# Third layer's experts on tokens sorted by expert; GpSimd's share of the delta rule cut

**Profiler page.** One profiled execution on the slowest core, in us unless ns is written; L12 is line 12 of the kernel. 1 busy time (PEld: TensorE's weight loads), 2 busy tenths in 40 slices (PEclk: granted clock), 3 DMA queues, 4 the chain that ended last, 5 costly groups with the idle time before them and its releaser, 6 DMA issues. The chain is left out here.

```text
span 4549.1 us, 94867 instructions
## 1 busy us (share of the span) xinstructions
PE 2967.7 (65%) x37223; PEld 2078.8 (46%) x37223; DVE 2544.8 (56%) x4450; ACT 1380.2 (30%) x2961; POOL 1150.9 (25%) x1967
## 2 busy tenths in 40 slices
PE   1375547778665999951792588867997135537685
PEld 1165236666425888851781322224554012216674
DVE  2445488887545555555122466643333789975553
ACT  2241312222331222220440355543443111114342
POOL 4030333434102444422223122210000046510210
PEclk9675778989887999975996788878998567766677
DMA  1230344444002000000880000000000022201100
GB/s 31 64 92 19 126 126 105 114 103 112 9 14 72 0 0 0 0 2 17 273 285 25 14 17 17 17 15 21 21 14 3 2 94 95 106 5 39 38 6 16
DMA packets 270042, 242.26 MB, mean 53 GB/s; under 512 B 126476, under 2 KB 230868, under 8 KB 265428
## 3 DMA queue, kind: packets, MB, share of 16 engines
q1 hardware_dynamic: 263156, 225.50, 17.1%
q0 software_dynamic: 6656, 13.64, 0.9%
HBM read 183.95 MB, written 55.12 MB: 53 GB/s over the span
## 5 line engine op out<-in xcount | busy, mean ns | idle before, releaser
L3132 POOL TENSOR_TENSOR s_ms_fed<-l3a_dtu,s_ms_bn 128x2048 f32<-128x2048 f32 x32 | 206.6, 6458 | 795.5 <-DMA s_ms_cn<-bc_scratch 664.1
L3195 PE MATMUL p_ms_py<-s_ms_state,ident_sb 128*128 128x512 f32 x256 | 187.9, 902 | 268.3 <-DVE s_ms_state L3176 268.3
L1956 PE MATMUL p_ls_pz<-s_ls_parts,s_ls_U 128*128 128x48 bf16 x7680 | 295.3, 184 | 3.5 <-DVE s_ls_parts L2107 3.5
L3173 DVE TENSOR_TENSOR_SCAN s_ms_state<-s_ms_decay,s_ms_fed 128x2048 f32<-128x2048 f32 x32 | 270.2, 8444 | 8.9 <-POOL s_ms_fed L3132 7.8
L2675 ACT ACTIVATE s_l2a_e<-p_l2a_pa 128x1024 f32<-128x1024 f32 x256 | 247.8, 1020 | 79.6 <-PE p_l2a_pa L2612 75.4
L1956 PEld LDWEIGHTS p_ls_pz<-s_ls_parts,s_ls_U 128*128 128x128 bf16 x7680 | 245.5, 96 | 9.2 <-DVE s_ls_parts L2107 3.9
L3195 PEld LDWEIGHTS p_ms_py<-s_ms_state,ident_sb 128*128 128x128 f32 x256 | 72.6, 298 | 384.3 <-DVE s_ms_state L3176 296.6
L2626 PE MATMUL p_l2a_pn<-s_l2a_e,s_l2a_columns 128*32 128x512 f32 x1024 | 160.0, 702 | 81.5 <-DVE s_l2a_sums L2757 80.2
L2079 DVE TENSOR_REDUCE s_ls_sums<-p_ls_pz 128x128 f32<-128x384 f32 (+1 forms) x256 | 116.6, 456 | 143.5 <-PE p_ls_pz L1956 142.9
L2697 POOL TENSOR_TENSOR s_l2a_spread<-s_l2a_query,s_l2a_hot 128x2048 f32<-128x2048 f32 x32 | 115.5, 3632 | 298.1 <-DVE s_l2a_query L2720 298.1
L2612 PE MATMUL p_l2a_pa<-s_l2a_spread,s_l2a_keys 32*128 32x512 f32 x1024 | 182.8, 711 | 4.5 <-ACT s_l2a_e L2675 2.9
(11 more groups left out here) (790 smaller groups left out, 7417.4 us busy)
## 6 DMA issues: line engine op xcount, KB each, us to landing
s_e_weights<-L1f_experts SPq DMA_DIRECT2D x96, 514.0 KB, 5.0
s_ms_bn<-bc_scratch SPq DMA_DIRECT2D x16, 1024.0 KB, 4.6
s_ms_cn<-bc_scratch SPq DMA_DIRECT2D x16, 1024.0 KB, 6.5
rel_scratch<-s_pos_padded SPq DMA_DIRECT2D x16, 516.0 KB, 4.8
s_l0a_pos<-rel_scratch SPq DMA_DIRECT2D x16, 512.0 KB, 4.8
qk_scratch<-s_dp_qk SPq DMA_DIRECT2D x16, 512.0 KB, 2.9
s_dm_near<-qk_scratch SPq DMA_DIRECT2D x16, 512.0 KB, 5.1
s_dm_steps<-decay_scratch SPq DMA_DIRECT2D x32, 256.0 KB, 4.5
```

The lines of the kernel that those rows point to most:

```text
L1956: mm = pe.matmul(pz[l][q][:, c * 3 * B:(c + 1) * 3 * B], w(c), x, start=False, stop=(i == len(terms) - 1), skip_group_check=True)
L3132: pool.tensor_tensor(fed[c][:], dtu[:, c, :], bn[p][:], ALU.mult).then_inc(fed_ready[c], 1)
L3173: dve.tensor_tensor_scan(state[c][:], decay[c][:], fed[c][:], 0.0, ALU.mult, ALU.add)\
L3195: mm = pe.matmul(py[c][:, part], core.ident[:], state[c][:, part], start=first, stop=True, skip_group_check=True)
```

**Old kernel.**

- median of 3 runs: 4559.99 us (4543.19 to 4560.36)
- profiled execution: time, span: 4551.02 us, 4549.1 us
- busy in the span: PE, DVE, ACT, POOL: 2967.7, 2544.8, 1380.2, 1150.9 us
- mean granted TensorE clock: 0.804 of full speed

**Computes.**

```python
def step(S, x):                       # first layer: per token, 8 heads, 4 memories
    qt, kt, vt, bt, gt = x
    S = S * jnp.exp(gt)[..., None, None]
    kv = jnp.einsum('bhk,ebhkv->ebhv', kt, S)
    delta = (vt[None] - kv) * bt[..., None]
    S = S + kt[None, :, :, :, None] * delta[..., None, :]
    ot = jnp.einsum('bhk,ebhkv->ebhv', qt * scale, S)
    return (S, ot)
```

```python
vals, idx = jax.lax.top_k(logits, TOPK)              # third layer, TOPK 2, E 8, width 512
scores = jax.nn.softmax(vals, axis=-1)
...
i_max = assign.reshape(b, t, TOPK).max(axis=-1)
for i in range(E):
    yi = jax.nn.gelu(x @ W2[i] * (x @ W1[i]), approximate=False) @ W3[i]
    y = jnp.where((i_max == i)[..., None], yi, y)
expert_outputs = jnp.where(token_mask[..., None] > 0, y[:, :, None, :], x[:, :, None, :])
return jnp.einsum('btkD,btk->btD', expert_outputs, scores)
```

**Change tried.** The third layer's router now also computes, for each token, a slot in an order sorted by expert, each expert's share padded to whole tiles of 128, and for each of 23 tiles its owner. `experts8` scatters the tokens into these slots in DRAM by indirect DMAs (one for each block), takes each tile through its owner's weights, which are loaded for each tile (six sets in flight), stores the outputs and gathers them back by indirect DMAs, weighs them once and adds them to the residual. In the delta rule the factor beta is no longer multiplied in on GpSimd (`strict_beta`, `Db`): VectorE takes it as a broadcast operand for `NT`, and ScalarE applies it as a scale when it copies `delta`, in four instructions in place of one. The four block products for `Z` become one over a zero-filled `raw`, and the turn of `Zb` into `Xb` moves from GpSimd to ScalarE.

```diff
                 def blocks_back(b):
                     g = b // 2
                     if b >= 2:
-                        sp.wait_ge(diag_ready, 4 * (b - 1))
+                        sp.wait_ge(diag_ready, b - 1)
                         sp.wait_ge(z_made, b - 1)
+                    else:
+                        sp.wait_ge(cleared, b + 1)
                     for k in range(4):
-                        sp.dma_start(raw[b % 2][HALF * k:HALF * k + HALF], core.z_scratch[g, group_at(g, b, k)]
+                        sp.dma_start(raw[b % 2][HALF * k:HALF * k + HALF, :, HALF * (k % 2):HALF * (k % 2) + HALF], core.z_scratch[g, group_at(g, b, k)]
                                      .rearrange("m (s t) -> s m t", t=HALF)).then_inc(z_in[b % 2], 16)
...
                     act.wait_ge(d_made, n + 1)
                     if n >= 2:
                         act.wait_ge(o_made, n - 1)
-                    act.activation(delta[c % 2][:].rearrange("p a e -> p (a e)"), pk[:, W:2 * W], ACT.Copy)\
-                        .then_inc(d_ready, 1)
+                    for a in range(PAIRS):
+                        share = beta_neg[:, b * NPC + a * NCH + c:b * NPC + a * NCH + c + 1]
+                        last_one = act.activation(delta[c % 2][:, a, :], pk[:, W + a * HV:W + (a + 1) * HV], ACT.Copy,
+                                                  scale=share)
+                    last_one.then_inc(d_ready, 1)
...
                     b, bl, be = i, i + 1, i + AHEAD
+                    g = (i + 2) // 2
+                    if i % 2 == 0 and 0 <= g < B // 2:
+                        act.wait_ge(solved, g + 1)
+                        if g:
+                            act.wait_ge(z_out, 32 * g)
+                        act.activation(Xb[:], Zb[g % 2][:].rearrange("p s t -> p t s"), ACT.Copy).then_inc(xb_ready, 1)
                     if b in there:
                         take_rest(b, 0)
...
-                    pool.memset(Z[k][:], 0.0).then_inc(cleared, 1)
-                pool.wait_ge(cleared, 2)
-                pool.wait_ge(const_in, 32)
-                for i in range(FIRST, END):
-                    bl, be = i + 1, i + AHEAD
-                    g = (i + 2) // 2
-                    if i % 2 == 0 and 0 <= g < B // 2:
-                        pool.wait_ge(solved, g + 1)
-                        if g:
-                            pool.wait_ge(z_out, 32 * g)
-                        pool.tensor_copy(Xb[:], Zb[g % 2][:].rearrange("p s t -> p t s")).then_inc(xb_ready, 1)
-                    if be in there:
-                        if be:
-                            pool.wait_ge(nt_ready, 2 * be)
-                        pool.tensor_tensor(strict_beta[:], over_mid(strict[:], NPC), over_last(
-                            scal_beta[:, be * NPC:(be + 1) * NPC], CH), ALU.mult).then_inc(sb_ready, 1)
-                    if bl in there:
-                        pool.wait_ge(scanned, 4 * bl + 4)
-                        if bl:
-                            pool.wait_ge(w_ready, 2 * bl)
-                            pool.wait_ge(cols_ready, 2 * bl)
-                        pool.tensor_tensor(Db[:], D[:], over_last(beta_neg[:, bl * NPC:(bl + 1) * NPC], CH), ALU.mult)\
-                            .then_inc(db_ready, 1)
-                        pool.wait_ge(z_in[bl % 2], 96 * (bl // 2) + 96)
-                        pool.wait_ge(db_ready, bl + 1)
-                        if bl >= 2:
-                            pool.wait_ge(d_made, NCH * (bl - 1))
-                        for q in range(2):
-                            for k, side, cols in ((2 * q, low(q), slice(0, HALF)), (2 * q + 1, high(q), slice(HALF, CH))):
-                                if bl or k:
-                                    pool.wait_ge(diag_ready, 4 * bl + k)
-                                pool.tensor_tensor(Z[bl % 2][side, :, cols], raw[bl % 2][side], D[side, :, cols], ALU.mult)\
-                                    .then_inc(diag_ready, 1)
-                        pool.wait_ge(diag_ready, 4 * bl + 4)
-                        pool.wait_ge(kq_made, 2 * bl + 2)
-                        pool.wait_ge(reach_in, 32 * bl + 32)
-                        pool.tensor_tensor(kT[bl % 2][:], kT[bl % 2][:], reach[:], ALU.mult).then_inc(k_scaled, 1)
-                        pool.tensor_tensor(qT[bl % 2][:], qT[bl % 2][:], reach[:], ALU.mult).then_inc(q_scaled, 1)
+                    pool.memset(raw[k][:], 0.0).then_inc(cleared, 1)
+                for bl in there:
+                    pool.wait_ge(scanned, 4 * bl + 4)
+                    pool.wait_ge(z_in[bl % 2], 96 * (bl // 2) + 96)
+                    if bl >= 2:
+                        pool.wait_ge(d_made, NCH * (bl - 1))
+                    pool.tensor_tensor(Z[bl % 2][:], raw[bl % 2][:], D[:], ALU.mult).then_inc(diag_ready, 1)
+                    pool.wait_ge(kq_made, 2 * bl + 2)
+                    pool.wait_ge(reach_in, 32 * bl + 32)
+                    pool.tensor_tensor(kT[bl % 2][:], kT[bl % 2][:], reach[:], ALU.mult).then_inc(k_scaled, 1)
+                    pool.tensor_tensor(qT[bl % 2][:], qT[bl % 2][:], reach[:], ALU.mult).then_inc(q_scaled, 1)
...
-                    dve.tensor_tensor(weights[b % 2][:, part_], F[m][:].rearrange("p (n t) -> p n t", t=CH), Db[:, part_],
+                    dve.tensor_tensor(weights[b % 2][:, part_], F[m][:].rearrange("p (n t) -> p n t", t=CH), D[:, part_],
                                       ALU.mult).then_inc(w_ready, 1)
...
-                    dve.wait_ge(sb_ready, b + 1)
                     if b:
                         dve.wait_ge(blk_out[(b - 1) % 2], 64 * ((b - 1) // 2) + 64)
                         dve.wait_ge(corner_ready, 2 * b)
                     part_ = slice(m * NPC // 2, (m + 1) * NPC // 2)
                     dve.tensor_tensor(NT[:, part_], F[2 + m][:].rearrange("p (n t) -> p n t", t=CH),
-                                      strict_beta[:, part_], ALU.mult).then_inc(nt_ready, 1)
+                                      over_last(scal_beta[:, b * NPC + m * NPC // 2:b * NPC + (m + 1) * NPC // 2], CH), ALU.mult).then_inc(nt_ready, 1)
...
+TILES8 = B + E2 - 1
+ROW8 = 3 * F1 * P
+
+
+def router8(nc, core, d, u, uT, slot, share, rest_share, owner):
...
+                pe.wait_ge(chosen, 1)
+                both = mine[:].rearrange("p b e -> p (b e)")
+                pe.matmul(pp[:, 0:B * E2], upto[:], both, start=True, stop=True)
+                pe.matmul(pp[:, B * E2:2 * B * E2], ones[:], both, start=True, stop=True).then_inc(prefixed, 1)
...
-                link(dve.tensor_tensor(dst, u, over_last(s1[:], D), ALU.mult))
...
+                dve.wait_ge(prefixed, 1)
+                link(dve.tensor_copy(here[:].rearrange("p e b -> p b e"), pp[:, B * E2:2 * B * E2].rearrange(
+                    "p (b e) -> p b e", e=E2)))
+                link(dve.tensor_tensor_scan(until_b[:].rearrange("p e b -> p (e b)"), going[:].rearrange("p e b -> p (e b)"),
+                                            here[:].rearrange("p e b -> p (e b)"), 0.0, ALU.mult, ALU.add))
+                link(dve.tensor_tensor(over[:], until_b[:, :, B - 1:B].to_broadcast([P, E2, B]), over_mid(starts[:], E2),
+                                       ALU.is_gt))
+                link(dve.tensor_reduce(tiles[:], over[:], AX.X, ALU.add))
+                link(dve.tensor_tensor_scan(until[:], one_row[:], tiles[:], 0.0, ALU.mult, ALU.add))
+                link(dve.tensor_tensor(past[:], over_last(number[:], E2), over_mid(until[0:1, :], TILES8), ALU.is_ge))
+                link(dve.tensor_reduce(owner_f[:], past[:], AX.X, ALU.add))
+                link(dve.tensor_scalar(owner_f[:], owner_f[:], float(E2 - 1), None, ALU.min))
+                link(dve.tensor_copy(owner, owner_f[:]))
+                link(dve.tensor_tensor(base[:], until[:], tiles[:], ALU.subtract))
+                link(dve.tensor_scalar(base[:], base[:], float(P), -1.0, ALU.mult, ALU.add))
+                link(dve.tensor_tensor(until_b[:], until_b[:], here[:], ALU.subtract))
+                link(dve.tensor_tensor(until_b[:], until_b[:], over_last(base[:], B), ALU.add))
+                link(dve.tensor_tensor(place[:], pp[:, 0:B * E2].rearrange("p (b e) -> p b e", e=E2),
+                                       until_b[:].rearrange("p e b -> p b e"), ALU.add))
+                link(dve.tensor_tensor(place[:], place[:], mine[:], ALU.mult))
+                link(dve.tensor_reduce(slot_f[:], place[:], AX.X, ALU.add))
+                link(dve.tensor_copy(slot, slot_f[:]))
...
+def experts8(nc, core, d, u, slot, share, rest_share, owner, y, dst):
+    SETS = 6
+        def ring(n, shape, k):
+            return [s.sb(f"{n}{i}", shape) for i in range(k)]
+        weights, rows, outs = ring("weights", [P, ROW8], SETS), ring("rows", [P, D], SETS), ring("outs", [P, D], 4)
+        xT, left, prod, mid = (ring(n, shape, 2) for n, shape in (
+            ("xT", [P, P]), ("left", [P, BANK]), ("prod", [P, BANK]), ("mid", [P, BANK])))
```

(166 more changed lines are left out.)

122 lines of the change are left out of this document (31 added, 91 removed).

**Predicted.** TensorE was taken to bound the third layer's experts and VectorE the delta rule. From 4560 us, minus 237 for the experts, plus 10 for the delta rule, it forecast 4333 us, range 4275 to 4395.

**After the run.** The edit saved 6.7% of the run time.

| | before | after |
|---|---|---|
| median | 4560.17 us (4 runs) | 4253.91 us (4244.89 to 4259.65, 4 runs) |
| ratio to before, with 95% interval | | 0.9334 (0.9319 to 0.9349) |
| profiled execution: span | 4549.1 us | 4243.1 us |
| granted TensorE clock | 0.804 | 0.798 |

A forecast was written before the change was run, and what follows sets the result against it.

The forecast's parts named there:

- the third layer's experts: Third layer's experts: about 405 us on the path before, 168 us after the change, so the stage saves about 237 us.
- The price of the sort: Third layer's experts: two serial strings of 16 indirect DMAs, 20 us each, plus some 5 us each for landing, loads, last steps.
- The tile and router terms: Third layer: 23 tiles at 4.5 us, 104 us, 4 us to fill; some 30 small VectorE router steps, about 10 us.
- The router's 30 steps: Third layer's router: some 30 small VectorE steps for the sort add about 10 us.
- the strings: Third layer's experts: two serial strings of 16 indirect DMAs, each DMA 0.96 us plus 0.30 us gap, 20 us a string.
- bound by VectorE, whose work stays the same, so GpSimd's relief buys little: Delta rule: VectorE sets its time with unchanged work, so taking work off GpSimd gains little; stage taken as 10 us slower.
- 10 us of loss: Delta rule: the whole changed stage was taken to become 10 us slower.
- The four copies of delta: Delta rule, ScalarE: one 0.38 us copy becomes four of 0.2 us, 64 times; about 28 us if nothing hides it.
- The rival of a slower end: Tiles serial at half clock, experts save only 110 us, delta rule loses 28 and 109.8 us: 4588 us; chance of slower 0.01.

**Why the prediction was wrong in size, and where it was right.**

The direction was right (faster, 0.97) and the size was not: 227 us were forecast, 306 were measured.

**The main cause of the outcome is the third layer's experts, and there the forecast held.** With the change to the experts alone the kernel ran at 0.9466 (0.9449 to 0.9483) of the time before, 244 us less of 4563, and the traces show 247 us less in that part; the forecast for it was 237 us. VectorE's busy and idle times had been added up to read the old stage, 405 us; from the last step of the old router to the residual's sum the trace has 403.9 us. TensorE was busy for 357 of the old loop's 394 us, and the sort leaves it 23 tiles of one expert each in place of 8 experts over 16 blocks, 128 such tiles' worth: TensorE's loop takes 97 us in place of 394, at a granted clock of 0.97 against 0.95 (both near the upper level, 2.4 GHz). The price of the sort came out as read from an indirect DMA elsewhere in the kernel before (0.96 us and a gap of 0.30): 27 us from the router's end to the first transpose, and 26 us from the last tile to the end of the sum, 25 each forecast; most of the 3 us more is that the first two indirect DMAs of the scatter took 2.55 and 1.94 us.

**The tile and router terms were slightly too large.** 4.5 us a tile and 4 us to fill were estimated, 108 us; a tile takes 4.03 us in steady state and all 23 take 97. The router's 30 steps were put at 10 us and took 5. The step that was mis-sized is the price of a product: 293 ns a record had been taken as 293 ns a product, but each product has two records that overlap, and four products of a tile pass in 1.06 to 1.16 us, under 0.3 us each; the waits between them are 0.43 and 0.31 us. The profile before had it: 132.8 us busy for the 1024 records of 512 down products, 0.26 us a product. The two terms together are 16 us too large; the strings, 3 us longer than forecast, and some 3 us at the stage's ends leave 10 us.

**The step that failed was "bound by VectorE, whose work stays the same, so GpSimd's relief buys little".** The number of VectorE's instructions in the delta rule stayed the same; their time did not. With the change to the delta rule taken back alone, the kernel ran at 0.9466 of the time before in place of 0.9334: this part gave about 60 us (52.7 between the two traces) where 10 us of loss were forecast, and that is most of the 79 us by which the forecast of 4333 us missed 4254. A VectorE instruction that reads two tiles in SBUF and meets a GpSimd instruction that reads SBUF and began before it lasts about as long as that one still runs: an elimination step of 0.42 us took 2.47 us beside a GpSimd product of 2.46 us, and one scan took 2.40 us against 0.68 on average after the change. Before the change GpSimd was busy for 243 us in this stage and 153 us of VectorE's busy time were such stretch; after it 118 and 67 us. Of what went, some 40 us had been beside GpSimd's block products for Z (64 of them, now 16 larger ones), 36 us beside its two multiplications with beta and 12 us beside its turn of Zb; 53 of the 67 us that stay are beside the scaling of kT and qT. Two runs show that this is the cause. Dead GpSimd multiplications, 62 us in all, which nobody waits for, put into the changed kernel, brought it from 0.9334 to 0.9443 (0.9427 to 0.9460) of the time before; dead memsets of 61 us at the same place, which read nothing, left it at 0.9335 (0.9318 to 0.9351). Side by side the two took 4311 and 4259 us. Shorter chains of waits through GpSimd are not needed for the gain: dead work left the chains as they were and cost nearly all of it. No run gave the chains back without the reads, so a few us of theirs are not ruled out. TensorE's granted clock in the stage rose from 0.87 to 0.91 with the change and was 0.86 with the dead multiplications; what part of the gain passes through it was not tested.

The Trainium skill's page "SBUF — State Buffer", section "Who interferes with whom", states that a VectorE instruction with two SBUF inputs contends with a GpSimd instruction that reads SBUF, not with one that only writes it. The traces agree, with 51 us between the dead multiplications and the memsets. The same page's section "Summary: rules for kernel authors" adds that the second of the two to issue waits until the first has finished. The traces agree for VectorE as the second, which it was in all 114 stretches of over 0.2 us before the change.

**It could have been read from the rows before.** The elimination (VectorE's solving of the delta rule's triangular systems) has two lines, a product and a difference, both `TENSOR_TENSOR` on the same shapes, and with shapes kept apart the groups by line of the kernel before (columns: line, engine, op, tiles, shapes, count, busy us, mean ns, idle before) show for 128x255:

```profile
L1595 DVE TENSOR_TENSOR s_dm_Zb<-s_dm_Zb,s_dm_part 128x255 f32<-128x255 f32 x16 | 17.8, 1115 | 0.6
...
L1592 DVE TENSOR_TENSOR s_dm_part<-s_dm_blocks,s_dm_Zb 128x255 f32<-128x255 f32 x16 | 6.6, 413 | 0.3
```

Two means, 413 and 1115 ns, for one shape on the same engine suggest that something outside the instruction lengthens it. The second mean hides two values: nine of the sixteen took 0.42 us and seven 2.00. This row alone did not get better: after the change its mean is 1316 ns, since seven of its steps still meet a GpSimd product, which is now 2.46 us long. GpSimd's busy time on its own, and what VectorE waited for in the rows of waits (1.0 us for GpSimd in the whole stage), both hid it: a stretched instruction shows as busy, not as waiting.

**What was given back.** VectorE's stretch fell by 88 us and the stage by 52.7, since VectorE's idle time grew by 35 us. About half of that, 18 us, is a longer wait for the elimination's next blocks to come back from DRAM (19.1 to 37.1 us). From the end of one elimination to the first step of the next, with that load in between, are 6.1 to 7.1 us before and 6.1 to 6.8 after; the four scans that VectorE runs in this gap went from 5.8 to 2.7 us. Their stretch had been hidden behind the load, so taking it away bought nothing there. Nor is a faster elimination the reason: with the dead multiplications, where the elimination is slower and these scans are as short, the wait is 36.5 us. The four copies of delta, put at 0.8 us a chunk and measured at 0.93, for which 28 us at most were feared, cost about 13 us of the stage when compared with a single copy, as waits of VectorE for TensorE (132.5 against 119.9 us); in the whole time this is 7 us, within the intervals. These two are nearly all of the 35 us.

**The rival of a slower end did not happen.** It had the tiles run one after another at half clock and ScalarE lose 109.8 us in waits for the elimination. ScalarE's turn of Zb does wait for the elimination as GpSimd's did, but ScalarE shows an idle time of only 0.2 us before its eight turns: its earlier work lasted until 0.3 to 1.8 us behind the elimination's end. The granted clock in the tile loop did not fall to half; it was 0.97.

About 6 us of the gain lie outside both stages and are left open.

**What to carry to other kernels.**

Where VectorE bounds a stage and GpSimd works beside it, compare VectorE's records of the same shape with each other before calling GpSimd off the path: what GpSimd reads in that time can be VectorE's time, one instruction of VectorE for each of GpSimd's. Taking work off GpSimd then pays although nothing waits for it, but only where VectorE's shorter instructions do not end in a wait for something else: of 88 us of stretch that went, some 17 were given back at once to one load. And where each token needs one of eight experts, the price of sorting (two strings of indirect DMAs at 1.26 us a block, and one set of weights loaded for each tile) is to be set against the TensorE passes that fall away; here 53 us against about 300.

**What the runs showed of the hardware that was not expected.**

VectorE's scan is stretched in the same way as its two-input products: 64 scans of 128x256 took 59.2 us before and 40.5 us after.

A copy with a single input in SBUF can be stretched too. Of the sixteen copies of 128x16 for `last`, which take 0.16 to 0.18 us, three took 1.18, 1.18 and 2.19 us before the change, each ending just behind a GpSimd product that had begun first. With the dead memsets one took 0.72 us, and a copy of the same size for `fall` 0.64 us, beside a memset that had begun first: for such copies GpSimd's writing alone was enough. So few cost next to nothing here.

The first two indirect DMAs of the scatter took 2.55 and 1.94 us on GpSimd, the fourteen others 0.95 to 0.96; during those two VectorE ran its product and its sum of 128x2048, 2.29 us each, and the DMAs ended 0.92 and 0.84 us behind VectorE's instructions. All five kernels with the sorted experts show the same times within 0.01 us. What in VectorE's instruction holds the DMA up was not tested.
